# Attention moved into the chunk loop of the first feed-forward stage, and two weight ternarizations moved to the first stage

### What does this kernel compute?

```python
xn = _layernorm(x)
q, k, v = (jnp.einsum('bsm,hmd->bhsd', xn, kernel[i]) for i in (0, 1, 2))
attn = jax.nn.softmax(jnp.einsum('bhsd,bhtd->bhst', q, k) * scale, axis=-1)
s = jnp.einsum('bhst,bhtd->bhsd', attn, v) ... @ WO
h = silu(tlin(xn, w1_w, w1_s)) * tlin(xn, w2_w, w2_s)
h = gelu(tlin(h, h1_w, h1_s)); h = gelu(tlin(h, h2_w, h2_s))
x = x + s * silu(tlin(h, w3_w, w3_s))
# layer 1
def absmean(W):
    Ws = W / (jnp.mean(jnp.abs(W)) + 1e-6)
    return jnp.sign(Ws) * jnp.minimum(jnp.round(jnp.abs(Ws)), 1.0)
g = silu(layernorm(gelu(xn @ absmean(W_fc).T)) @ absmean(W_proj).T)
```

### What does the change do?

Stage C goes. Each chunk of D now runs attention for its 512 queries: for each of the 8 head pairs it loads K and V of the pair, runs a unit of attention, and then four of the 32 blocks of the w1 and w2 projections. Attention has two score buffers in PSUM instead of three and four buffers of exponentials instead of eight; K and V have one buffer each. The w1 and w2 projections have one PSUM bank each instead of two. V is stored in DRAM by head pair. Several buffers of the chunk's end are shared, and the ternarizations stand in stage A ahead of the normalization.

```diff
 # stage A, ahead of the loop that normalizes and stores x
+            g_tz1 = self._emit_ternarize("wfcm", "wfc16m", HB, sc)
+            self._emit_ternarize("wprojT", "wproj16", HB, sc,
+                                 guard=g_tz1, bufs=self._tz_bufs,
+                                 prev=self._tz_prev)
             st_tok = [None] * 4
             for i in range(NT):
...
 # stage B, the store of v
-                            vst_store[tt % 2] = p.dma(
-                                "sync", f"b_vst{tt % 2}",
-                                self.d["v_scr"][q * (QT // 128) + tt],
-                                vst[tt % 2][:, :], waits=[tev])
+                            for hp in range(KB):
+                                tvs = p.dma(
+                                    "sync", f"b_vst{tt % 2}",
+                                    self.d["v_scr"][hp, :,
+                                                    ttg * 130:(ttg + 1) * 130],
+                                    vst[tt % 2][:, 130 * hp:130 * hp + 130],
+                                    waits=[tev])
+                            vst_store[tt % 2] = tvs
...
 # stage D (phase_C is removed)
+        NAP = 4
-            xnf = [sc.sbuf(f"d_xnf{i}", [128, 512], BF16) for i in range(KB)]
-            hof = [sc.sbuf(f"d_hof{i}", [128, 512], BF16) for i in range(KB)]
+            kpb = [sc.sbuf("c_k0", [128, T], BF16)]
+            vpb = [sc.sbuf("c_v0", [128, NTB * 130], F16)]
+            hof = xnf = [sc.sbuf(f"d_xnf{i}", [128, 512], BF16)
+                         for i in range(KB)]
...
-            g0t = [sc.sbuf(f"d_g0_{i}", [128, 512], F32) for i in range(8)]
+            g0t = [sc.sbuf(f"d_g0_{i}", [128, 512], F32) for i in range(4)]
-            x1sl = sc.sbuf("d_x1sl", [128, D], F32)
-            xsl = [sc.sbuf(f"d_xsl{j}", [128, D], F32) for j in range(2)]
+            x1sl = s0sl
+            xsl = [sc.sbuf("d_xsl0", [128, D], F32)] * 2
-            sq = sc.sbuf("d_sq", [128, D], F32)
+            sq = sgt
-            g_tz1 = self._emit_ternarize("wfcm", "wfc16m", HB, sc)
-            g_tz2 = self._emit_ternarize("wprojT", "wproj16", HB, sc,
-                                         guard=g_tz1, bufs=self._tz_bufs,
-                                         prev=self._tz_prev)
...
             for c in range(NCH):
...
+                for hp in range(NHEAD // 2):
+                    jk = hp % 2
+                    tk = p.dma("sync", "c_kld", kpb[0][:, :],
+                               self.d["k_scr"][hp * 128:(hp + 1) * 128, :],
+                               waits=[kcons[0]])
+                    tq = p.dma("sync", "c_qld", qch[jk][:, :],
+                               self.d["q_scr"][hp * 128:(hp + 1) * 128,
+                                               c * 512:(c + 1) * 512],
+                               waits=[qcons[jk]])
+                    tv = p.dma("sync", "c_vld", vpb[0][:, :],
+                               self.d["v_scr"][hp], waits=[vcons[0]])
+                    def emit_scores(tb):
+                        r = tb % 2
+                        w = [tk, tq, exp_tok.get((tb - 2) % NTB),
+                             normg.get(2 * r), normg.get(2 * r + 1)]
...
+                    for tb in range(NTB):
+                        emit_scores(tb)
+                        if tb >= 2:
+                            last = emit_av(tb - 2)
+                    last = emit_av(NTB - 2)
+                    last = emit_av(NTB - 1)
...
+                        ho_store[x] = p.dma(
+                            "sync", f"c_host{x}",
+                            self.d["ho_scr"][h * 64:(h + 1) * 64,
+                                             c * 512:(c + 1) * 512],
+                            hout[x][:, :], waits=[t_nm])
+                    kcons[0] = p.tok("tensor")
+                    qcons[jk] = p.tok("tensor")
+                    vcons[0] = p.tok("tensor")
+                    for m in range(4 * hp, 4 * hp + 4):
+                        j = m % 2
+                        tl1 = p.dma("sync", f"d_w1l{j}", w1b[j][:, :],
+                                    self.d["w1m16"][m],
+                                    waits=[w1l_tok[j], self.wwait("w12")])
+                        tl2 = p.dma("sync", f"d_w2l{j}", w2b[j][:, :],
+                                    self.d["w2m16"][m],
+                                    waits=[w2l_tok[j], self.wwait("w12")])
...
+                        wg = [te1_guard]
+                        tm1 = p.op("tensor", mm1, waits=[tl1, txn] + wg)
+                        te1 = p.op("scalar", lambda e, j=j, m=m:
+                                   e.activation(tmpA[j][:, :], self.pb[6][:, :],
+                                                AF.Silu,
+                                                scale=scl["w1s"][:, m:m + 1]),
...
+                        tm2 = p.op("tensor", mm2,
+                                   waits=[tl2, ev_hin.get((m - 1) % HB)]
...
+                ho_ready = [self.p.dtok("c_host0"), self.p.dtok("c_host1")]
                 for i in range(KB):
                     tho = p.dma("sync", "d_hofl", hof[i][:, :],
                                 self.d["ho_scr"][i * 128:(i + 1) * 128,
                                                  c * 512:(c + 1) * 512],
-                                waits=[hof_cons])
+                                waits=[hof_cons, xnf_cons, te1_guard]
+                                + ho_ready)
...
 # the chunk's end
-                    bank1, bank2 = ts % 2, 2 + ts % 2
+                    bank1, bank2 = ts * 2, ts * 2 + 1
...
-                                waits=[tmo, t_sg_prev])
+                                waits=[tmo, t_sg_prev, lnapply_tok,
+                                       lnsq_tok, x1_store])
```

More of the change, by code:

```diff
@@ L648, in phase_B @@
+                            vst_store[tt % 2] = tvs
                         xnf_consumed = p.tok("tensor")
                 wload[wj] = p.tok("tensor")
[L651 to L765, removed]
-                                    waits=[t_bc, ho_store[x], t_nm_prev[x]])
-                        t_cp_prev[x] = t_cp
-                        norm_guard = t_cp
-                        t_nm = p.op("vector", lambda e, x=x, avbank=avbank:
-                                    e.tensor_tensor(hout[x][:, :],
-                                                    self.pb[avbank][0:64, :],
-                                                    bcf[x][:, :], ALU.mult),
-                                    waits=[t_cp, ho_store[x]])
-                        t_nm_prev[x] = t_nm
-                        ho_store[x] = p.dma(
-                            "sync", f"c_host{x}",
-                            self.d["ho_scr"][h * 64:(h + 1) * 64,
-                                             sci * 512:(sci + 1) * 512],
-                            hout[x][:, :], waits=[t_nm])
-                    qcons[jq] = p.tok("tensor")
-                kcons[jk] = p.tok("tensor")
@@ L861, in phase_D @@
         NCH = T // 512
+        NTB = T // 128
+        NAP = 4
         with self.scope() as sc:
-            xnf = [sc.sbuf(f"d_xnf{i}", [128, 512], BF16) for i in range(KB)]
-            hof = [sc.sbuf(f"d_hof{i}", [128, 512], BF16) for i in range(KB)]
+            kpb = [sc.sbuf("c_k0", [128, T], BF16)]
+            vpb = [sc.sbuf("c_v0", [128, NTB * 130], F16)]
+            qch = [sc.sbuf(f"c_q{j}", [128, 512], BF16) for j in range(2)]
+            attAB = [sc.sbuf(f"c_at{i}", [128, 1024], F16) for i in range(NAP)]
+            rden = sc.sbuf("c_rden", [1, 1024], F32)
+            bcf = [sc.sbuf(f"c_bcf{x}", [64, 512], F32) for x in range(2)]
+            hout = [sc.sbuf(f"c_ho{x}", [64, 512], BF16) for x in range(2)]
+            hof = xnf = [sc.sbuf(f"d_xnf{i}", [128, 512], BF16)
+                         for i in range(KB)]
             w1b = [sc.sbuf(f"d_w1b{j}", [128, KB * 128], BF16) for j in range(2)]
@@ L913, in phase_D @@
             tok_w3sbc = t_c2
+            exp_tok = {}
+            av_tok = {}
+            t_nm_prev = [None, None]
+            normg = {0: tok_w3sbc, 1: tok_w3sbc}
+            kcons = [None, None]
+            qcons = [None, None]
+            vcons = [None, None]
+            ho_store = [None, None]
+            t_bc_prev = [None, None]
+            t_cp_prev = [None, None]
+            s23_guard = None
             xnf_cons = None
@@ L924, in phase_D @@
             ev_hout = {}
+            te1_guard = None
             x1_store = None
@@ L929, in phase_D @@
             prev_guard = []
-            tz_guard = [g_tz1, g_tz2]
+            tz_guard = []
             prev_s0 = {}
+            g0_guard = {}
             t_sg_prev = None
@@ L940, in phase_D, with emit_av, mm1, mm2 @@
                                 waits=[xnf_cons], transpose=True)
+                for hp in range(NHEAD // 2):
+                    jk = hp % 2
+                    jkk = 0
+                    tk = p.dma("sync", "c_kld", kpb[0][:, :],
```

(191 more changed lines are left out.)

34 lines of the change are left out of this document (18 added, 16 removed).

### Where does the old version spend its time?

How to read it: one execution, slowest core, us unless ns; L and a number is a source line. 1 busy time by engine, 2 the same in 40 slices (tenths; PEclk the granted TensorE clock), 3 DMA queues, 4 the chain that set the end, 5 groups by cost and what they waited for, 6 DMA issues and landing times.

```text
span 18081.8 us, 119757 instructions; the slowest of 8 cores (17958.3 to 18081.8 us)
## 1 busy us (share of the span) xinstructions
PE 10369.7 (57%) x39884; PEld 3825.1 (21%) x39884; DVE 5039.2 (28%) x7592; ACT 4811.3 (27%) x6001; POOL 112.5 (1%) x215
## 2 busy tenths in 40 slices
PE   0036777777402989889889898751433333332357
PEld 0012111111101434334334344320100000000123
DVE  0000000000022010100100100012888888888921
ACT  0011777777500010111111101111333333332300
POOL 0000000000010000000000000000000000000000
PEclk9987888788755889999999999765555555555578
DMA  9963000000123434444434444321111101111032
GB/s 116 117 114 93 9 8 9 8 11 8 41 90 101 128 121 140 141 132 153 132 132 153 132 138 148 113 75 54 31 35 35 35 18 36 35 35 34 18 111 92
DMA packets 698333, 1415.04 MB, mean 78 GB/s; under 512 B 264738, under 2 KB 387747, under 8 KB 627892
## 3 DMA queue, kind: packets, MB, share of 16 engines
q1 hardware_dynamic: 670612, 1216.52, 21.6%
q0 software_dynamic: 27120, 190.85, 6.7%
HBM read 1278.52 MB, written 292.18 MB: 87 GB/s over the span
## 4 chain that ended last, share of the span: by engine, by line
PE 46%; DVE 23%; SPq 10%; DMA 8%; issue 8%; ACT 5%; DVEq 1%; POOL 0%; ACTq 0%; POOLq 0%
PE pl L1003 10%; PE pl L1029 10%; SPq L125 8%; DVE s_ht L1477 7%; DVE s_bu L1471 4%; PE pl L723 4%; DVE s_cht L1492 3%; PE pl L697 3%; PE pl L1063 3%; PE pl L960 3%; PE pl L969 3%; PE pl L729 2%; ACT c_at L711 2%; DMA tz_b<-wfcm 2%; DMA tz_b<-wprojT 2%
## 5 line engine op out<-in xcount | busy, mean ns | idle before, releaser
L711 ACT ACTIVATE c_at<-pl,c_cpool 128x1024 f16<-128x1024 f32 x2048 | 2089.7, 1186 | 657.9 <-PE pl L703 654.8
L1003 PE MATMUL pl<-d_hin,d_whb 128*128 128x512 bf16 x8192 | 1836.7, 389 | 9.8 <-DVE d_hin L987 7.9
L1029 PE MATMUL pl<-d_hmid,d_whb 128*128 128x512 bf16 x8192 | 1825.6, 387 | 9.4 <-ACT d_hmid L1015 8.3
L1535 PE MATMUL pl<-f_hh,c_onescol 128*1 128x512 bf16 x256 | 127.9, 500 | 2008.5 <-ACT f_hh L1528 2008.5
L1084 DVE TENSOR_TENSOR d_g<-pl,d_w3sbc 128x512 f32<-128x512 f32 x64 | 39.0, 682 | 4391.4 <-PE pl L1063 4391.4
L1477 DVE TENSOR_TENSOR_SCAN s_ht<-s_at,s_st,s_bu 128x512 f32<-128x512 f32 x896 | 1150.3, 1284 | 96.0 <-DVE s_bu L1471 3.2
L1466 ACT ACTIVATE s_at<-s_dl,s_A 128x512 f32<-128x512 f32 x1024 | 705.4, 717 | 1611.9 <-DVE s_ht L1477 1609.0
L697 PE MATMUL pl<-c_q,c_k 64*128 64x512 bf16 x2048 | 854.2, 430 | 392.2 <-DMA c_q<-q_scr 392.2
L1003 PEld LDWEIGHTS pl<-d_hin,d_whb 128*128 128x128 bf16 x8192 | 816.6, 100 | 1030.1 <-issue 235.3
L1029 PEld LDWEIGHTS pl<-d_hmid,d_whb 128*128 128x128 bf16 x8192 | 813.5, 99 | 1021.4 <-issue 198.5
L590 PE MATMUL pl<-b_xnf,b_w 128*128 128x512 bf16 x1024 | 280.2, 448 | 1233.1 <-DMA b_xnf<-xn_tm 1233.1
(11 more groups left out here) (188 smaller groups left out, 9532.2 us busy)
## 6 DMA issues: line engine op xcount, KB each, us to landing
d_whb<-h1m SPq DMA_DIRECT2D x256, 1024.0 KB, 4.9
d_whb<-h2m SPq DMA_DIRECT2D x256, 1024.0 KB, 4.9
d_w1b<-w1m SPq DMA_DIRECT2D x256, 256.0 KB, 2.7
d_w2b<-w2m SPq DMA_DIRECT2D x256, 256.0 KB, 2.7
d_w<-w3T SPq DMA_DIRECT2D x256, 256.0 KB, 4.8
f_wfb<-wfc16m SPq DMA_DIRECT2D x256, 256.0 KB, 2.6
h1m<-h1m POOLq DMA_DIRECT2D x4, 8192.0 KB, 575.2
h2m<-h2m POOLq DMA_DIRECT2D x4, 8192.0 KB, 892.5
```

The costliest lines, as they stand in the source:

```text
L711: e.activation(attAB[tb % NAP][:, :], self.pl[r][:, :], AF.Exp, scale=self.cp(2)),
L1003: r = e.matmul(self.pb[bank][:, :], whb[j][:, kb * 128:(kb + 1) * 128], hin[kb][:, :], start=(kb == 0), stop=(kb == HB - 1))
L1029: r = e.matmul(self.pb[bank][:, :], whb[j][:, kb * 128:(kb + 1) * 128], hmid[kb][:, :], start=(kb == 0), stop=(kb == HB - 1))
```

### What were the times without the change?

| what | before |
|---|---|
| time, median of 2 | 18199.1 us (18012.29 to 18385.91) |
| profiled execution: time | 18083.78 us |
| profiled execution: span of its slowest core | 18081.8 us |
| TensorE matmuls busy | 10369.7 us (57%) |
| VectorE busy | 5039.2 us (28%) |
| ScalarE busy | 4811.3 us (27%) |
| granted TensorE clock, mean of the slowest core | 0.765 |

### What was predicted before the run?

Attention was taken as bound by a mixture of ScalarE, TensorE and the gap between units, the fusion as serial on TensorE. Sum: 18,084 + 416 (units) + 160 (chunk's end) + 40 (ternarizing) = 18,700 us, range 18,200 to 19,200.

### Faster or slower?

New time over old: 1.0301, so slower.

The kernel after takes 18604.48 us (median of 11 runs, 18387.19 to 18841.59), the kernel before, measured beside it, 18103.68 us (10 runs, 17819.16 to 18545.97). The ratio is 1.0301, 95% interval 1.0214 to 1.0389: slower by about 540 us (3.0% of 18,104; the two medians lie 501 us apart), inside the range forecast.

The account below looks back on a forecast made before the run.

Parts of the forecast that it names:

- the ternarizing isn't hidden by its move to stage A: Stage A's end: ternarizing stands ahead of the normalizing, behind the weight casts; 966 us move there, some 1,000 with the casts' tail.
- The wait for q between units: Between attention units: the 6.1 us wait per unit goes, as q loads under the projections.
- the projections wait about 5 us for weights: Between attention and projections: weights queue behind the head stores, 2.7 us and the store's issue, about 5 us per unit.
- the projections start at the lower clock: Each unit's projections, after the pause for weights: 18 us instead of 15.4.
- K and V, with one buffer each, come late: Before the next unit's attention: loaded after the last projection weights, 6.5 us each, about 5 us of it exposed.
- the shared buffers of the chunk's end: Each chunk's end: x1 with s0, one x slice, hof with xnf; estimated 20 us a chunk, 160 in all.
- the 416 forecast: Attention units with their projections in the chunks: 69.7 us against 63.2 per unit, 64 x 6.5 = 416 us more.

### Why was the prediction right, and where its parts were wrong?

The main cause: the end of each chunk. Put alone into the kernel before, it cost 287 us (18,038 against 17,751 us); taken out of the kernel after, 305 us came back (17,932 against 18,237). These spans are means over the four cores of a die, not times of whole runs. The end is more than half of the 3.0% (about 540 us).

The mechanism is serialization. The four gate tiles that are left hold the gates of two slices, so the gates are no longer made ahead: they stand in one loop with the output matmuls and the normalization. VectorE and ScalarE work in program order, so a slice's gates stand behind the normalization of the slice before: stores of x1 lie 17.6 to 19 us apart instead of 9.7 to 11, and TensorE meets each slice's matmuls after a pause (40.8 us of waiting for gates per chunk, 7.6 before). ScalarE also loads tables eight times per chunk (1.283 us each) instead of twice. The Trainium skill, "ScalarE: Activation LUTs", section "Rules for kernel authors", asks to group work by table set; the trace agrees, but the six more loads explain at most 7.7 of the 21 us by which the end grew (90 instead of 69). Besides, h1's weights are queued behind head outputs that must wait for the projections: 10 us per chunk.

Point by point:

- Forecast: the ternarizing isn't hidden by its move to stage A, and some 40 us are added. Right in kind. Moved alone, it changed the time from 17,751 to 17,735 us: stage D gave back 916 us, stage A took 901. The reason given was partly wrong: the ternarizing waits for no casts; its first reduction starts at 1,037 us, right behind the statistics of x.
- Forecast: the wait for q between units (6.1 us) goes, and the projections wait about 5 us for weights that stand behind the head stores. Right: 5.3 us per unit for w1. The exchange saved nothing: the pause behind a unit of attention was 12.8 us before and is 12.8 us after. With the first four of these loads put ahead of the unit the pause fell to 7.5 us and the kernel took 17,868 us instead of 18,237 to 18,295.
- Forecast: the projections start at the lower clock and take 18 instead of 15.4 us. Right: 141.8/8 = 17.7 us of matmul per unit. After a pause of about 13 us the first two sets of eight matmuls took 3.57 and 3.16 us at a granted clock of 0.50, later ones 1.89 at 1.00. The Trainium skill, "TensorE: Matmul & The Clock Gate", section "Part 1: The HAM clock gate", says that idleness throttles and activity releases the clock; the trace agrees.
- Forecast: K and V, with one buffer each, come late, about 5 us of it exposed. The step that failed, 320 us of the sum. The next scores start 0.3 to 0.5 us behind the projections: K is issued 6.6 us before they end, and lands in 5.1. (The forecast put V at K's 6.5 us, for which its rows had no figure; V took 8.2, and is wanted later than K.) With the projections moved behind all eight units the pause between units was 16.5 us instead of about 13, but the projections ran warm (113 us per chunk), and the time was nearly the same (18,332 us). Interleaving hides the loads and pays in cold starts: no gain.
- Forecast: the shared buffers of the chunk's end, estimated, cost 20 us a chunk, 160 in all. Mis-sized: 31 us by the trace (21 in the slices, 10 ahead of h1), 287 to 305 in time. Of the three buffers it named (x1 on s0, one x slice, the head outputs in xn's place), only the last cost time, through the order of loads; the slices' 21 us come from the gates, which it did not name. With x1 on s0 and one x slice kept, but all gates made first, the slices were back at 10 us.
- Left out altogether: V stored by head pair. Eight times as many stores of 260-byte rows made stage B 669 us, against 570 in the kernel with the ternarizing alone moved. In that kernel, though, stage A was 67 us longer, so that up to the first score the two differ by 32 us.

So the time was right in part by luck: too much for K and V was set against too little for the chunk's end and nothing for V. A unit with its projections costs 522/8 = 65.3 us where the parts took 47.8 + 14.1 = 61.9: 212 us in all, half of the 416 forecast. By the traces the 3.4 us are 2.3 for the cold projections, 0.6 for attention itself and 0.5 of waiting at the next scores. The terms as measured, 287 for the chunk's end, 212 for the units, 32 for stages A and B and -16 for the ternarizing, add up to 515 us; the kernels differ by 477 to 544. The terms come from different cores and chips, so this agreement is no closer than some tens of us.

What it comes down to: interleaving two stages in program order on engines that work in order overlapped nothing here by itself. Attention took 35.5 us per unit after and 35.0 before, and what the fusion needed in SBUF was paid for at the chunk's end.

### What carries over to other kernels?

When buffers are cut to make room for a fusion, look at what the cut does to program order: a loop that made all gates first and now makes them slice by slice puts two engines and TensorE into one chain. Ask of each cut buffer which wait it adds; here two cost 10 to 20 us per chunk and three cost nothing. A load that can be issued ahead of a store in the same queue should be: putting four weight loads ahead of the head stores brought about 370 us here. The two repairs were not run together.

### What was not expected?

Stage B's V pass depends on how V is cut: 32 stores land in a median of 2.1 us, 256 stores of an eighth each in 5.5, and the pass goes from 158 to 253 us. And a cold start costs attention less than projections: in the kernel before, two to four blocks of keys of a unit take 1.5 us instead of 1.0, and the blocks right behind them only 0.87 until ScalarE's 1.0 us sets the pace again, so that part is made up; the first 16 matmuls of a unit's projections take 6.36 us from their first start to that of the next set, where warm sets take 2 x 1.72, and the 2.9 us are lost.
